# First layer attention: values as stationary columns in quarters of the array, probabilities moving, output turned and normalised by sums from columns of ones

## The edit

The values are kept as 32 columns for each head, 8 of values and 24 of ones. For each head the values are now stationary (128x32) and the turned probabilities (128x128) move; the four heads g of a group j go to the four column quarters of the array, and their results stand turned, in 32 partitions each, over the 128 queries of column block j of the bank. So the bank holds the unnormalised output of all 16 heads, turned, with the sum of each head in rows beside it. VectorE copies the bank (128x512) to `Ox`; one matmul with the constant `share` spreads each head's sum over the rows of its values, back into the same bank; VectorE takes the reciprocal of the bank (128x512) and multiplies it with `Ox` into `OT`. The output projection becomes four matmuls, one for each j, with the weights laid out to match. The accumulation of row sums in the exponentials, the transposes of the output and their copy go. The matmul with `share` for patch n - 1 stands behind the turning of group 0 of patch n on TensorE; on VectorE its reciprocal and product stand ahead of the residual and of the maxima of patch n + 1.

```diff
@@ -1370,7 +1370,7 @@
 VCH = 51
 
 
-def build_layer0(nc, x_d, wqk, bqk, wv, bvr, wo, rows, wr, rbias, tri, wg, wu, wd, cw_d, sel_d, ident_d, x1_d, xn1_d):
+def build_layer0(nc, x_d, wqk, bqk, wv, bvr, wo, rows, wr, rbias, tri, wg, wu, wd, cw_d, sel_d, share_d, ident_d, x1_d, xn1_d):
 
 
 
@@ -1390,7 +1390,8 @@
             return sems[-1]
 
         Wqk, Bqk = sb("Wqk", [P, 2 * G0, P]), sb("Bqk", [P, 2 * G0])
-        Wv, Bv, Wo = sb("Wv", [P, C]), sb("Bv", [P, C]), sb("Wo", [P, C])
+        Wv, Bv, Wo = sb("Wv", [P, C]), sb("Bv", [P, C]), sb("Wo", [P, HG, C])
+        share = sb("share", [P, P])
         row2 = sb("row2", [2, C])
         Wr, Rb, Tri = sb("Wr", [P, E]), sb("Rb", [P, E]), sb("Tri", [P, E * E])
         Wg, Wu, Wd = sb("Wg", [P, EM * EI]), sb("Wu", [P, EM * EI]), sb("Wd", [P, PAIRS, C])
@@ -1404,12 +1405,12 @@
         norms = [[sb(f"st{i}", [P, T4, 6]), sb(f"mv{i}", [P, T4, 2]), sb(f"pad{i}", [P, 1]), sb(f"va{i}", [P, T4]),
                   sb(f"rstd{i}", [P, T4]), sb(f"vt{i}", [P, T4])] for i in range(2)]
         qk = sb("qk", [P, 2, 2 * G0, L])
-        V = sb("V", [P, 2, T4, C])
+        V = sb("V", [P, 2, T4, H0, 32])
         Pe = sb("Pe", [P, 2, H0, P])
-        nm, su, rc = sb("nm", [P, 2, H0]), sb("su", [P, 2, H0]), sb("rc", [P, 2, H0])
+        nm = sb("nm", [P, 2, H0])
         PT = sb("PT", [P, 2, G0, P])
-        O = sb("O", [P, 2, T4, C])
-        OT = sb("OT", [P, L])
+        Ox, rc = sb("Ox", [P, HG * P]), sb("rc", [P, HG * P])
+        OT = sb("OT", [P, 2, T4, HG * P])
         ex, sg, sbi = sb("ex", [P, T4 * E]), sb("sg", [P, T4 * E]), sb("sbi", [P, T4 * E])
         c1, c2 = sb("c1", [P, T4 * E * E]), sb("c2", [P, T4 * E * E])
         rk, cwt = sb("rk", [P, T4 * E]), sb("cwt", [P, T4 * E])
@@ -1431,11 +1432,11 @@
         s_rp, s_ex = sem("rp"), sem("ex")
         s_idt, s_cwp, s_cwT, s_cb = sem("idt"), sem("cwp"), sem("cwT"), sem("cb")
         s_s, s_nm, s_exp = sem("s"), sem("nm"), sem("exp")
-        s_pt, s_pte, s_pv, s_rc, s_O, s_op, s_OT = (sem(n) for n in ("pt", "pte", "pv", "rc", "O", "op", "OT"))
+        s_pt, s_pte, s_pv, s_Ox, s_sh, s_rc, s_OT = (sem(n) for n in ("pt", "pte", "pv", "Ox", "sh", "rc", "OT"))
         s_g, s_gs, s_u, s_hid, s_hs, s_acc, s_x1 = (sem(n) for n in ("g", "gs", "u", "hid", "hs", "acc", "x1"))
         s_x1p, s_x1T = sem("x1p"), sem("x1T")
         block = ctx.enter_context(nc.Block())
-        CONSTS, INI = 15 * 16, 2 + KC + 1
+        CONSTS, INI = 16 * 16, 2 + 2 + KC + 1
         NORM = 4 + RSQRT_STEPS
         ROUTE = 14
 
@@ -1456,7 +1457,8 @@
 
             load(0)
             for dst, src in ((idn, ident_d), (Wqk, wqk), (Bqk, bqk), (Wv, wv), (Bv, bvr), (Wo, wo), (row2, rows),
-                             (Wr, wr), (Rb, rbias), (Tri, tri), (Wg, wg), (Wu, wu), (Wd, wd), (cw, cw_d), (sel, sel_d)):
+                             (Wr, wr), (Rb, rbias), (Tri, tri), (Wg, wg), (Wu, wu), (Wd, wd), (cw, cw_d), (sel, sel_d),
+                             (share, share_d)):
                 sp.dma_start(dst[:], src).then_inc(s_c, 16)
             load(1)
             for b in range(B + 2):
@@ -1475,6 +1477,9 @@
             nc.gpsimd.memset(xnT[:], 0.0).then_inc(s_ini, 1)
             nc.gpsimd.memset(ones2[:], 1.0).then_inc(s_ini, 1)
 
+            nc.gpsimd.memset(V[:, :, :, :, 0:D0], 0.0).then_inc(s_ini, 1)
+            nc.gpsimd.memset(V[:, :, :, :, D0:32], 1.0).then_inc(s_ini, 1)
+
         @block.tensor
         def _(pe):
             mul, flip = nc.tensor.matmul, nc.tensor.transpose
@@ -1508,27 +1513,24 @@
                 b, t = n // T4, n % T4
                 past(pe, s_pte, HG * n + j + 1)
                 if j == 0:
-                    past(pe, s_O, n)
+                    past(pe, s_rc, n)
                     past(pe, s_V, b + 1)
                 for g in range(G0):
-                    d = slice((g * HG + j) * D0, (g * HG + j + 1) * D0)
-                    w = mul(bO[:, d], PT[:, (HG * n + j) % 2, g], V[:, b % 2, t, d], start=True, stop=True)
+                    w = mul(bO[32 * g:32 * g + 32, j * P:(j + 1) * P], V[:, b % 2, t, g * HG + j], PT[:, (HG * n + j) % 2, g],
+                            start=True, stop=True, tile_position=(0, 32 * g))
                 w.then_inc(s_pv, 1)
 
 
-            def out_turned(b):
-                if has(b):
-                    past(pe, s_ex, min(b + 2, B))
-                    past(pe, s_hs, PAIRS * b)
-                    past(pe, s_O, T4 * (b + 1))
-                    for t in range(T4):
-                        w = flip(gA[:, t * P:(t + 1) * P], O[:, b % 2, t], idn[:])
-                    w.then_inc(s_op, 1)
+            def shares(n):
+                past(pe, s_Ox, n + 1)
+                mul(bO[:], share[:], Ox[:], start=True, stop=True).then_inc(s_sh, 1)
+
 
             def gate(b, m):
                 if has(b):
                     if m:
-                        past(pe, s_OT, b + 1)
+                        past(pe, s_ex, min(b + 2, B))
+                        past(pe, s_hs, PAIRS * b)
                     else:
                         past(pe, s_x1, b)
                         past(pe, s_cwT, b + 1)
@@ -1603,14 +1605,15 @@
                 if not has(b):
                     return
                 past(pe, s_cwT, min(b + 2, B))
-                past(pe, s_OT, b + 1)
+                past(pe, s_OT, T4 * (b + 1))
                 past(pe, s_hs, PAIRS * (b + 1))
                 for t in range(T4):
                     o, q = gB[:, t * P:(t + 1) * P], slice(t * P, (t + 1) * P)
                     for k in range(KC):
                         mul(o, xnT[:, b % 3, k + t * P:k + (t + 1) * P], diag[:, k], start=k == 0, stop=False)
                     mul(o, ones2[:], row2[:], start=False, stop=False)
-                    mul(o, OT[:, q], Wo[:], start=False, stop=False)
+                    for j in range(HG):
+                        mul(o, OT[:, b % 2, t, j * P:(j + 1) * P], Wo[:, j], start=False, stop=False)
                     for m in range(PAIRS):
                         w = mul(o, hs[:, m, q], Wd[:, m], start=False, stop=m == PAIRS - 1)
                 w.then_inc(s_acc, 1)
@@ -1623,10 +1626,10 @@
                     for j in range(HG):
                         if has(b):
                             turn(n, j)
-                            if j:
-                                mix(n, j - 1)
-                        if (r, j) == (0, 0):
-                            out_turned(b - 1)
+                        if j == 0 and n > 0 and has((n - 1) // T4):
+                            shares(n - 1)
+                        if j and has(b):
+                            mix(n, j - 1)
                         if (r, j) == (0, 1):
                             gate(b - 1, 0)
                         if (r, j) == (0, 2):
@@ -1672,11 +1675,9 @@
                 past(act, s_nm, HG * n + h + 1)
                 if h == 0:
                     past(act, s_pt, HG * (n - 1))
-                    past(act, s_rc, n - 1)
                 for g in range(G0):
                     i = h * G0 + g
-                    w = f(Pe[:, n % 2, i], K4[h][:, g * P:(g + 1) * P], ACT.Exp, bias=nm[:, n % 2, i:i + 1], scale=1.0,
-                          accum_out=su[:, n % 2, i:i + 1])
+                    w = f(Pe[:, n % 2, i], K4[h][:, g * P:(g + 1) * P], ACT.Exp, bias=nm[:, n % 2, i:i + 1], scale=1.0)
                 w.then_inc(s_exp, 1)
 
             def turned(n, j):
@@ -1684,12 +1685,6 @@
                     past(act, s_pt, HG * n + j + 1)
                     past(act, s_pv, HG * n + j - 1)
                     f(PT[:, (HG * n + j) % 2].rearrange("p g q -> p (g q)"), bT[:], ACT.Copy).then_inc(s_pte, 1)
-
-            def out_turned(b):
-                if has(b):
-                    past(act, s_op, b + 1)
-                    past(act, s_acc, b)
-                    f(OT[:], gA[:], ACT.Copy).then_inc(s_OT, 1)
 
             def gates(b):
                 if has(b):
@@ -1730,8 +1725,6 @@
                     for j in range(HG):
                         if has(b):
                             turned(n, j)
-                        if (r, j) == (0, 1):
-                            out_turned(b - 1)
                         if (r, j) == (0, 3):
                             gates(b - 1)
                         if (r, j) == (1, 1):
@@ -1812,18 +1805,21 @@
                         red(nm[:, n % 2, h * G0:(h + 1) * G0], K4[h][:].rearrange("p (g j) -> p g j", g=G0), AX, ALU.max,
                             negate=True).then_inc(s_nm, 1)
 
+            def taken(n):
+                past(dve, s_pv, HG * (n + 1))
+                past(dve, s_OT, n)
+                nc.vector.tensor_copy(Ox[:], bO[:]).then_inc(s_Ox, 1)
+
             def normalise(n):
+                if not 0 <= n < T4 * B:
+                    return
                 b, t = n // T4, n % T4
-                past(dve, s_exp, HG * (n + 1))
-                past(dve, s_O, n - 1)
```

(32 more changed lines are left out.)

## What the kernel has to compute

```python
x = L0_attn_x                                  # (8, 512, 128)
xn = _layernorm(x, axis=-1)
# attention within patches of 128 tokens: 16 heads of 8 channels
xp = xn.reshape(B * 4, 128, 128)
q, k, v = heads(xp @ Wq + bq), heads(xp @ Wk + bk), heads(xp @ Wv + bv)
scores = einsum('bhtd,bhTd->bhtT', q, k) / sqrt(8)
w = softmax(scores, axis=-1)
out = einsum('bhtT,bhTd->bhtd', w, v)
attn = out.reshape(B * 4, 128, 128) @ Wo + bo
x = x + attn + routed_experts(xn) + depthwise_causal_conv(xn)
...
xn = _layernorm(x, axis=-1)
x = x + _L1_attn_ref(xn, ...) + _L1_ffn_ref(xn, ...)   # a state space layer and six local-attention layers
```

## The kernel as it stood

| | |
|---|---|
| time, median of 3 runs | 6183.51 us (6175.67 to 6191.33) |
| profiled execution, its own time | 6212.88 us |
| span of the profile | 6211.1 us |
| busy over the span | PE 5147.1 us (83%), DVE 4505.2 us (73%), ACT 3832.5 us (62%) |
| the stretch 45 to 560 us, in the first layer | PE 476.48 us of 515.00, PEld 384.80, ACT 310.82, DVE 223.50, POOL 0.00, granted clock 0.80 |

### Profiler output for the unedited kernel

How to read it: one execution, slowest core, us unless ns; L and a number is a source line. 1 busy time by engine, 2 the same in 40 slices (tenths; PEclk the granted TensorE clock), 3 DMA queues, 4 the chain that set the end, 5 groups by cost and what they waited for, 6 DMA issues and landing times. The chain is left out here.

```text
span 6211.1 us, 137521 instructions
## 1 busy us (share of the span) xinstructions
PE 5147.1 (83%) x44336; PEld 3439.2 (55%) x44336; DVE 4505.2 (73%) x9193; ACT 3832.5 (62%) x12862; POOL 2863.8 (46%) x3602
## 2 busy tenths in 40 slices
PE   7997899999999999999999999999997556666665
PEld 6775555555555555555555555555554135555554
DVE  4442777777777777777777777777773368888864
ACT  5563566666666666666666666666663456777650
POOL 0000655655565555655655566556552024444430
PEclk8886999999999999999999999999997667777766
DMA  0001111121112111121112111211111100000002
GB/s 16 13 13 52 49 44 44 50 60 49 44 46 58 53 46 44 49 62 46 46 51 59 48 45 50 57 51 44 49 46 36 51 16 0 0 0 0 0 12 84
DMA packets 215676, 245.78 MB, mean 40 GB/s; under 512 B 18281, under 2 KB 195570, under 8 KB 214002
## 3 DMA queue, kind: packets, MB, share of 16 engines
q1 hardware_dynamic: 215026, 237.48, 13.8%
HBM read 38.22 MB, written 16.78 MB: 9 GB/s over the span
## 5 line engine op out<-in xcount | busy, mean ns | idle before, releaser
L829 POOL TENSOR_TENSOR rot<-mm 128x512 f32<-128x512 f32 x768 | 1080.6, 1417 | 683.9 <-DVE mm L601 683.9
L705 ACT ACTIVATE Pm<-bS,nm 128x96 f32<-128x96 f32 x3072 | 994.9, 340 | 1.1 <-DVE nm L567 0.5
L823 POOL TENSOR_TENSOR rot<-rot,ir 128x1024 f32<-128x1024 f32 x384 | 790.7, 2080 | 18.9 <-POOL ir L147 7.4
L754 ACT ACTIVATE qT<-bM 128x512 f32<-128x512 f32 x384 | 229.3, 597 | 814.1 <-PE bM L464 814.1
L417 PEld LDWEIGHTS bO<-PT,Vb 96*64 96x64 f32 x12288 | 434.8, 141 | 488.4 <-ACT PT L719 347.5
L464 PE MATMUL bM<-idn,rot 128*128 128x128 f32 x3072 | 516.6, 293 | 200.2 <-DVE kT L627 117.9
L1122 ACT ACTIVATE n_dA<-ssm_dt,n_A 128x64 f32 (+1 forms) x2064 | 614.5, 355 | 97.2 <-DVE n_mt L1212 97.0
L705 ACT ACTIVATION_READ_ACCUMULATOR Pm<-bS,nm 128x1 f32 x3072 | 634.6, 207 | 0.0
L417 PE MATMUL bO<-PT,Vb 96*64 96x64 f32 x12288 | 542.4, 232 | 85.6 <-ACT PT L719 82.5
L464 PEld LDWEIGHTS bM<-idn,rot 128*128 128x128 f32 x3072 | 353.1, 146 | 388.1 <-DVE kT L627 184.6
L738 ACT ACTIVATE sq<-bA 128x512 f32<-128x512 f32 x384 | 228.7, 596 | 525.2 <-PE bA L429 525.2
(11 more groups left out here) (247 smaller groups left out, 11179.2 us busy)
## 6 DMA issues: line engine op xcount, KB each, us to landing
Vb<-Vn SPq DMA_DIRECT2D x192, 384.0 KB, 4.1
Vb<-Vn SPq DMA_DIRECT2D x192, 256.0 KB, 3.9
Vb<-Vn SPq DMA_DIRECT2D x192, 96.0 KB, 3.9
Wqk<-f_wqk SPq DMA_DIRECT2D x6, 1024.0 KB, 5.7
xq<-xT SPq DMA_DIRECT2D x48, 128.0 KB, 2.8
xw<-xT SPq DMA_DIRECT2D x48, 128.0 KB, 3.2
xf<-xT SPq DMA_DIRECT2D x48, 128.0 KB, 2.3
xq<-xT SPq DMA_DIRECT2D x48, 127.8 KB, 3.0
```

What stands on the lines that cost most here:

```text
L705: w = f(Pm[:, n % 2, i], bS[:, half * 512 + k * KB:half * 512 + (k + 1) * KB], ACT.Exp, bias=nm[:, n % 2, i:i + 1], scale=1.0, accum_out=s ...
L823: tt(a, a, inv.unsqueeze(3).broadcast_to([P, T4, HG, DH]), ALU.mult).then_inc(s_kn, 1)
L829: tt(rot[:, par, j], mm[:, j % 2, 0], mm[:, j % 2, 1], ALU.add).then_inc(s_rope, 1)
```

## On the chip

Slower: a run takes 3.3% more time than it did.

The changed kernel took 6387.45 us (median, 6385.69 to 6389.25) against 6185.19 us before: the ratio is 1.0328, interval 1.0311 to 1.0346. It is about 202 us slower.

The account below looks back on a forecast made before the run. TensorE was taken as the narrow bound, busy 476 of 515 us. VectorE's path adds 2.8 us per patch, 90 us, less 30 us saved on TensorE: 60 us slower, 6245 us, range 6180 to 6315.

Parts of the forecast that it names:

- The direction: Whole kernel: slower, chance 0.74, against 0.16 for faster and 0.10 for within 0.3%.
- the mechanism of the first layer: First layer's patches: VectorE's reciprocal delays the next maxima and TensorE's first product; 2.8 us more on the path per patch.
- TensorE's term: TensorE, per patch: faster weights times values, less the share matmul and added output products; nets about 0.9 us less.
- in patches which still bind: TensorE over 32 patches: its saving of 30 us counts where it still binds, subtracted from 90 us.
- The reciprocal's length: VectorE, each patch: reciprocal over 512 elements estimated at 3.5 us, from 6.75 ns an element.
- What hides it: First layer's patches: neighbouring batches' work and shorter exponentials hide about half of the maxima's 5.5 us later start.
- nothing hidden: First layer's patches: if nothing hides the reciprocal's path, 4 us per patch give 6310 us.
- the maxima and the bank: Behind VectorE's reciprocal: the next patch's maxima start some 5.5 us later; TensorE's first product waits for the bank.

Follow-up runs that it names:

- reciprocal off bank and maxima: Changed kernel with VectorE copying the bank to SBUF, then next patch's maxima, then the reciprocal of the copy: 6349.14 us, ratio to before 1.0235.

## Looking back

### Why the prediction was wrong

The forecast was 6245 us, with a range up to 6315 us; 6387 us was measured. The direction and the mechanism of the first layer were right, its size was half of what came, and a second cause outside the first layer was not in the sum at all.

**The measured outcome has two causes.** (1) VectorE's reciprocal over the whole 128x512 bank, 3.36 us in each of 32 patches, stands in VectorE's order ahead of work that the other engines wait for. With a copy of 0.69 us in its place, the division left out and nothing else changed, the kernel took 6259.6 us, 128 us less. (2) The change lengthened TensorE's program by 448 instructions, 224 records of matrix multiply and their loads, ahead of the local stage (six layers of one loop), and the loop there, whose code is the same, then ran 63 us slower over five of its layers. With idle products of ones added to the kernel *before* that move its later code as far, it took 6257 us instead of 6184; with 16 such products added to the changed kernel, which move the loop on by another 64 instructions, it took 6317 us instead of 6387. With the copy and the 16 idle products together the changed kernel took 6188 us. In the profiles: the first layer 721.0 us against 587.8 us in the padded kernel before (133 us), the stretch of five layers of the local stage 3456.4 us against 3393.0 us in the padded changed kernel (63 us); together 196 of 202 us.

**TensorE's term: right in kind, and worthless.** I took 0.3 us for a group of four heads, eight records in column quarters, instead of 0.97 us; the trace has 0.42. The product that spreads the sums took 1.02 us (1.1 forecast), and one output tile went from 2.17 to 2.84 us, the 0.7 us per patch forecast. So TensorE's net gain, at full clock, was some 0.6 us per patch, not 0.9. Of it nothing reached the time: TensorE was busy 61.6 of 82.0 us in a batch, where it had been busy 59.5 of 64.9, and even with the copy in the reciprocal's place a batch took 65.4 us or more. To subtract 30 us "in patches which still bind" was the wrong step. Eight records with 128 columns moving took 0.42 us in quarters, against 1.06 us for eight on the whole array.

**The reciprocal's length: right.** From 6.75 ns an element, read between reciprocals of 16 and 32 elements, I made 3.5 us; it was 3.36 us, 6.6 ns an element.

**What hides it: the step that failed.** I let work of neighbouring batches and shorter exponentials hide half, 2.8 us of 5.5 on the path in each patch. The batch grew by 17 us, 4.3 us a patch. That is above the 4 us that I gave for nothing hidden (6310 us), a price that was itself below its own terms (5.5 us of delay less 0.9 us saved is 4.6); and with the second cause undone the kernel took 6317 us, just above the range. I had named the maxima and the bank as what waits, but priced one path. Three things wait behind the reciprocal: with the maxima alone put ahead of it, 36 us came back; with the maxima ahead and the bank released by a copy, 38 us, which is no more than that; with the second gate's product, which I had not named, ahead of it too, 87 us, though VectorE then had 32 copies more to do. So it is the place and not VectorE's load (it was busy 47.8 of 82.0 us) that made most of the loss; the other 41 of the 128 us stay open. TensorE could not fill the gap with its projections, as they stand behind the very product that waits for the bank, in an order that is fixed.

**The clock: not in the sum.** After a wait of 2.95 us behind VectorE's reciprocal (changed kernel) the granted clock from 355 to 362.5 us was 0.54, and two records of a 128x512 product took 2.08 us instead of 1.11; after one of 5.68 us (reciprocal off bank and maxima) it was 0.56 from 429 to 440 us. With the copy in the reciprocal's place a batch at 0.85 took 69.8 us, its neighbours at 0.95 66.0 and 65.4, and the average of five was 67.3. Against the changed kernel's 82.0 us at 0.85 that is 12.2 us a batch at the same clock, where the copies are shorter by 10.7, and some 2.5 us more by the clock. In eight batches the two make about 98 and 20 us of the 125 us by which the first layer became shorter, so the clock is only a part of why the copy returned 128 us and not the 85 us of 32 x 2.67. That shorter waits raised the clock is argued, not shown, as one batch with the copy had 0.85 too.

**The place of the code: a whole cause missed.** The local stage runs its body in a loop of two iterations a turn. In the changed kernel a turn had, behind a wait of up to 1 us at the jump, a second one of 1.4 to 1.9 us with nothing to release it, and then half clock (granted clock 0.50 from 2142 to 2146 us):

```profile
2138.39 0.49 PE L377 MATMUL bS<-mk,idb 128*128 128x384 bf16 x2 [0.97 <-issue]
2138.81 0.88 PE L385 MATMUL bS<-kT,qT 64*64 64x96 f32 x28
2141.12 0.58 PE L385 MATMUL bS<-kT,qT 64*64 64x96 f32 x4 [1.44 <-issue]
2141.64 2.07 PE L429 MATMUL bA<-Wqk,xq 128*128 128x512 f32 x2
```

Before, at the same point of a turn:

```profile
2001.61 0.48 PE L377 MATMUL bS<-mk,idb 128*128 128x384 bf16 x2 [1.20 <-issue]
2002.03 0.89 PE L385 MATMUL bS<-kT,qT 64*64 64x96 f32 x32
2002.85 1.12 PE L429 MATMUL bA<-Wqk,xq 128*128 128x512 f32 x2
```

The same 32 records stop after 28, and the next product takes 2.07 us instead of 1.12. The stretch has 18 such waits, 29.4 us together. TensorE was also busy 3113.6 us in it, against 3082.5 us for the same 30406 records in the changed kernel with 16 idle products. The two make 60 of the 63 us. The padding shows that the place decides. That the wait is for instructions is an inference from the packets of queue q8, which the page of the profile calls instruction packets (kernel before; changed; changed with 16 idle products):

```profile
q8 instruction: 363, 5.95, 0.4%
```

```profile
q8 instruction: 386, 6.32, 0.4%
```

```profile
q8 instruction: 365, 5.98, 0.4%
```

In the stretch they are 273, 291 and 273, and 291 in the padded kernel before: one packet more for each of the 18 waits. In the changed kernel a packet of this queue landed 1.2 to 1.6 us before each of the waits ended. That its landing is what ends the wait is not named by the trace. Where the loop turns there is a wait in both kernels, 1.20 and 0.97 us in the rows above. A turn had one wait with 0 and with 512 instructions added and two with 448. Three places were tried, so by what step the place counts is not shown.

### What to carry to other kernels

Before a long instruction goes into the fixed order of an engine, list all that stands behind it there and who waits for it: maxima, the release of a bank, another batch's product. Moving one consumer ahead gives back only a part while the next one waits: 36 us here, and 87 us when all three were moved. And compare a stretch that the change doesn't touch: where its time moved, pad the program of the kernel before by as many instructions at a point where the engine waits, and only then credit or blame the change for what is left.

### What the runs showed of the hardware

- The same loop took 3393 or 3460 us by where its instructions stand in TensorE's program: 3460.8 us with 448 instructions more than before, 3393.0 us with 512 more. The slower loop has 18 waits more in this stretch (29.4 us together in the changed kernel, each 1.4 to 1.9 us; 28.7 us in the padded kernel before), and 18 instruction packets more (291 against 273). In the total this was 72 us one way and 70 us the other, more than 1% from code that does nothing.
- A reciprocal of 128x512 took 3.36 us on VectorE, 4.9 times the copy of the same size (0.69 us).
- Waits of 1.4 us (local stage) to 5.7 us (first layer) on TensorE were followed by stretches at half clock (granted clock 0.50 from 2142 to 2146 us in the changed kernel, and from 431 to 437 us with the reciprocal off bank and maxima), in which the same product took 2.07 us instead of 1.12 us; waits of 1.20 us (kernel before, 1.00 from 2001 to 2005 us) and 1.59 us (changed kernel, 1.00 from 373 to 379 us) were not.
- Four exponentials without their row sums took 1.14 us from the start of the first to the end of the last (355.44 us, changed kernel), four with the sums 1.50 us (301.46 to 302.96 us, kernel before). ScalarE was less busy by 5.7 us in a batch (41.14 to 35.45), of which the time shows nothing.
